# A two-layer graph network on one core: the fills of the first stage started at once and its weights loaded last, the middle stage given kept edge rows, a shorter norm and its carries ahead

## The chip, the cores and the metric

The kernel runs on one core of a Trainium2 chip. The metric is the device time of one execution in microseconds (us). TensorE is written PE, VectorE DVE, ScalarE ACT, GpSimd POOL and SyncE SP. SP, ACT and POOL each issue DMAs on a queue of their own; in the profile they are q1 (SP), q10 (ACT) and q0 (POOL, indirect gathers and scatters).

## The reference

A graph of 3125 nodes (64 features) and 103125 edges, sorted by destination. `x` goes through two layers, each added to it:

```
h = relu(layernorm(x))
x = x + L0(h)      # q,k,v = h@W+b; score = exp(clip(k[src].q[dst]/8)); wv = segsum(v*score)/(segsum(score)+1)
                   # h' = h@Wf + bf + (wv@Wo + bo);  L0 = h' + layernorm(h')*gamma + beta
h = relu(layernorm(x))
x = x + L1(h)      # per edge: wk, wv = mlp2(edge_attr_64); k, v = tensor_product(h[dst], edge_attr_9, w, C)
                   # softmax over edges of q[src].k; segment sum of v*alpha; @W_out + h@W_self; batch norm over nodes
```

`edge_attr_9` (the spherical rows, nine numbers per edge) enters only the second layer.

## The kernel before

The edges are cut into 808 tiles of 128, taken four at a time: 202 supertiles. Five stages follow one another, each a block or two in which every engine has an instruction stream written out by hand, with semaphores between them and a barrier of all engines at a block's end:

1. **First stage** (lines 293 to 739). A first block loads `dst`, `src` and `x`, normalizes `x` and finds out whether the edges are sorted (`near`, `down`, `unsorted`). A second block would sort them and is passed over here. A third block reads the edge rows back in tiles (`dst_r`, `src_r`, semaphore `rows_in`), transposes them, counts for each node where its edges begin (`tile_rows` gathers on POOL, `inner_n` on DVE), projects q, k, v (`kvq`), writes the tables `q0_tab` and `kv0_tab`, fills `q0_edge` (26 MB) with zeros in 32 DMAs (`fills`, at most four in flight) and then lets POOL scatter each node's q row to the first edge of that node (25 indirect DMAs, line 621). Seven rows `qfirst`, gathered by POOL from `q0_tab`, are written last by SP (line 548). The scatter must wait until all fills have landed (`filled`) and until the begins are known (`start_ready`).
2. **First edge stage** (802 to 1003): 202 supertiles of attention sums, and the edge weights of the second layer.
3. **Middle stage** (1066 to 1395): sums that run over tile borders are carried (`lrows`, `last`, `full`, `cshift`, `crows`, `carry0_tab`, `car`), the layer's output and norm are computed in four groups of node columns (`update(g)`), `h1_tab` and `q1_tab` are written, q is scattered to `q1_edge` (`q1n`, line 1125), the first tiles of `xg` are gathered. In the same stage the spherical rows (`sh_rows`, 3.6 MB) are loaded, split (`sh_halves`, `sh_parts`) and stored by component.
4. **Second edge stage** (1395 to 1830): 202 supertiles of tensor products. For each, POOL gathers four `xg` tiles of `h1_tab` and multiplies k by q (`times_q`).
5. **Last stage**: carries, output projection, batch norm, store.

Waits that matter here: `put_carry` on POOL needs `crows` from ACT; `car` is loaded by SP when all seven carries are put; DVE's `present` needs the own rows (`own_got_a`, `own_got_b`), its `average` needs `car`; `update(g)` needs `average(g)` through PE and ACT; POOL's scatter of a group needs `q_out` of that group. POOL takes its instructions in the order written, so the seven `qfirst` gathers stand behind the 26 `tile_rows` gathers and ahead of the scatter.

Of the kernel before, what the change touches and what calls it, by code (L numbers as in the profile page):

```python
# [16 lines left out]
F32 = mybir.dt.float32  # L17
# [104 lines left out]
def gnn(nc, x, src, dst, ea64, ea9, Wq0, bq0, Wk0, bk0, Wv0, bv0, Wo0, bo0, Wf0, bf0, g0, be0,  # L122
# [12 lines left out]
    with ctx:  # L135
# [60 lines left out]
        RING = 4  # L196
# [23 lines left out]

        ph = ExitStack()
        with ph:
            def tsb(name, shape, dt=F32):
# [5 lines left out]
            padi = tsb("padi", [1, EP - E + P], I32)  # L229
# [15 lines left out]
            tile_rows = tsb("tile_rows", [P, NJ + 1, P], I32)  # L245
            start_n = tsb("start_n", [NP, NJ])
# [4 lines left out]
            kvq = tsb("kvq", [NP, NJ, 3 * D])  # L251
# [3 lines left out]
            x_in, lin, rows_in, pad_set, zero_set = sem("x_in"), sem("lin"), sem("rows_in"), sem("pad_set"), sem("zero_set")  # L255
            consts, poolc, dstep, rows_cast = sem("consts"), sem("poolc"), sem("dstep1"), sem("rows_cast")
            tpose, tpose_out, last_mm = sem("tpose"), sem("tpose_out"), sem("last_mm")
            var1, std1, h_ready, w2z = sem("var1"), sem("std1"), sem("h_ready"), sem("w2z")
            hT_mm, hT_out, proj_mm, proj_out, tabs = (sem("hT_mm"), sem("hT_out"), sem("proj_mm"),
                                                      sem("proj_out"), sem("tabs"))  # L260
            filled = [sem(f"filled{k}") for k in range(4)]
            tiles_ready, tiles_got, start_ready = sem("tiles_ready"), sem("tiles_got"), sem("start_ready")
            q0_put = sem("q0_put")
            q_scat, first_set, first_got, first_put = sem("q_scat"), sem("first_set"), sem("first_got"), sem("first_put")
            w0_in = sem("w0_in")
            into_ready, into_mm, dst16_set, dst16_out, mask_zero, mask_set, mask_out = (sem("into_ready"), sem("into_mm"), sem("dst16_set"), sem("dst16_out"), sem("mask_zero"),
                                                                   sem("mask_set"), sem("mask_out"))
# [4 lines left out]
            n_groups = [(0, 2)] + [(a, min(a + 5, NJ + 1)) for a in range(2, NJ + 1, 5)]  # L272
# [3 lines left out]
            near = tsb("near", [P, 2, NTE], I32)  # L276
# [24 lines left out]
            with nc.Block() as block:  # L301
                @block.sync
                def _(sp):
# [3 lines left out]
                    for a, b in even(0, NP):  # L307
                        sp.dma_start(xs[a:b, :, :], x.rearrange("(p j) d -> p j d", j=NJ)[a:b]).then_inc(x_in, 16)
# [1698 lines left out]
```

## Time and profile before

| what | us |
| --- | --- |
| median of 3 runs (3427.87 to 3428.89) | 3428.14 |
| the profiled execution | 3427.73 |
| its span (first to last instruction) | 3426.0 |
| first stage, 0 to 158.9 | 158.9 |
| first edge stage, 158.9 to 1224.9 | 1066.0 |
| middle stage, 1224.9 to 1371.7 | 146.8 |
| second edge stage, 1371.7 to 3301.4 | 1929.7 |
| last stage, 3301.4 to 3426.0 | 124.6 |

The profiled execution's time is its span and 1.73 us around it. A stage begins where its first engine starts after the barrier. An engine's share of a stage says little by itself: the rows below name, for each wait, what ended it.

### The profile page before, as it was taken

Reading aid. Unit: us, or ns where it says so; the run is one execution under the profiler, and the core shown is the slowest. Engines: PE = TensorE matmul, PEld = TensorE weight load, DVE = VectorE, ACT = ScalarE, POOL = GpSimd, SP = SyncE. Lnnn points to the kernel's source line nnn. Section 1 sums busy time; section 2 is a strip of 40 time slices with the busy share of each in tenths; the row PEclk is TensorE's granted clock in tenths of the full one; section 3 lists DMA queues with packets and bytes.
Section 4 is the critical chain, followed back from the end, with each engine's and each line's share of the span. In section 5 each row is a group of like instructions: output and inputs, shape, how many; then the busy total and the mean of one; then the engine's idle time right before and its main releaser. Section 6 shows DMA issues by size and latency. Waiting matters only on the chain. (4 is left out here: it accounts for less than half of the span.)

```text
span 3426.0 us, 84186 instructions
## 1 busy us (share of the span) xinstructions
PE 3082.6 (90%) x23119; PEld 2878.2 (84%) x23119; DVE 2736.1 (80%) x4974; ACT 1975.9 (58%) x4762; POOL 2385.2 (70%) x1997
## 2 busy tenths in 40 slices
PE   2099999999999943899999999999999999999964
PEld 1088888888888842799999999999999999999953
DVE  5366666666666643899999999999999999999953
ACT  1033333333333331788888888888888888888830
POOL 3577777777777755577777777777777777777630
PEclk9599999999999965899999999999999999999975
DMA  7599999999999962777777777777777777777721
GB/s 297 164 272 279 281 277 281 277 281 278 281 279 281 275 204 70 194 215 213 214 215 216 215 216 216 216 217 213 214 215 216 215 216 216 216 216 214 219 83 36
DMA packets 807557, 763.44 MB, mean 223 GB/s; under 512 B 399265, under 2 KB 668032, under 8 KB 806734
## 3 DMA queue, kind: packets, MB, share of 16 engines
q1 hardware_dynamic: 630826, 641.34, 62.0%
q0 software_dynamic: 56640, 87.65, 11.9%
q10 hardware_dynamic: 120030, 33.79, 4.5%
q8 instruction: 21, 0.34, 0.0%
q14 instruction: 40, 0.32, 0.0%
HBM read 471.62 MB, written 291.76 MB: 223 GB/s over the span
## 5 line engine op out<-in xcount | busy, mean ns | idle before, releaser
L1513 POOL DMA_INDIRECT xg<-h_tab,src_i x792 | 1133.0, 1431 | 220.5 <-issue 192.0
L809 POOL DMA_INDIRECT kv<-kv_tab,src_i x808 | 799.4, 989 | 246.1 <-issue 245.2
L1573 PE MATMUL bank<-C_hi,z_hi 128*128 128x256 f32 x4040 | 657.5, 293 | 0.1
L1573 PE MATMUL bank<-C_lo,z_hi 128*128 128x256 f32 x4040 | 603.8, 279 | 0.0
L1573 PEld LDWEIGHTS bank<-C_hi,z_hi 128*128 128x128 f32 x4040 | 530.6, 189 | 1.1 <-issue 0.3
L1573 PEld LDWEIGHTS bank<-C_lo,z_hi 128*128 128x128 f32 x4040 | 530.6, 188 | 0.0
L933 DVE TENSOR_TENSOR wsb<-bank,b 128x512 f32<-128x512 f32 x404 | 279.4, 691 | 297.4 <-PE bank L997 297.3
L1573 PE MATMUL bank<-C_hi,z_lo 128*128 128x256 f32 x3232 | 510.4, 280 | 0.0
L1625 ACT ACTIVATE z_hi<-z 128x1024 fp32r<-128x1024 f32 x404 | 426.5, 1056 | 142.1 <-PE bank L1573 137.8
L1730 DVE TENSOR_TENSOR z_lo<-z,z_hi 128x1024 fp32r<-128x1024 f32 x404 | 492.5, 1219 | 4.0 <-ACT z_hi L1625 3.9
L1523 POOL TENSOR_TENSOR kq<-kvs,q_of 128x512 f32<-128x512 f32 x202 | 261.8, 1296 | 310.8 <-DVE kvs L1751 310.8
L997 PE MATMUL bank<-W,hid 128*128 128x256 f32 x1616 | 446.6, 399 | 3.0 <-DVE wsb L933 2.0
L1573 PEld LDWEIGHTS bank<-C_hi,z_lo 128*128 128x128 f32 x3232 | 435.6, 188 | 0.0
L997 PEld LDWEIGHTS bank<-W,hid 128*128 128x128 f32 x1616 | 274.9, 190 | 93.4 <-DVE wsb L933 64.9
L1616 ACT ACTIVATE xT<-bank 64x256 f32<-64x256 f32 x808 | 306.3, 379 | 57.9 <-PE bank L1549 48.6
L867 ACT ACTIVATE hid<-bank,b 128x512 f32<-128x512 f32 x202 | 138.8, 687 | 331.0 <-PE bank L987 331.0
L1642 ACT ACTIVATE same<-drow,dst_e 128x128 f32<-128x128 int16 x808 | 259.0, 391 | 5.1
L1712 DVE TENSOR_TENSOR z<-bank,xT 128x512 f32<-128x512 f32 x404 | 256.5, 671 | 0.0
L1751 DVE TENSOR_TENSOR kvs<-win,bank 128x512 f32<-128x512 f32 x404 | 252.0, 659 | 1.9 <-PE bank L1573 1.9
L1703 DVE TENSOR_TENSOR z<-xT,sh 128x1024 f32<-128x1024 f32 x202 | 246.3, 1219 | 3.4 <-DMA sh<-sh_tab 3.4
L1601 PE MATMUL bank<-va,same 128*128 128x136 f32 x1616 | 229.6, 285 | 0.9 <-ACT rowt L1679 0.9
L957 PEld LDWEIGHTS bank<-feat,same 128*128 128x128 f32 x1616 | 212.0, 192 | 10.4
(259 smaller groups left out, 5203.6 us busy)
## 6 DMA issues: line engine op xcount, KB each, us to landing
w_tab<-wsb SPq DMA_DIRECT2D x202, 512.0 KB, 3.5
sh<-sh_tab SPq DMA_DIRECT2D x404, 256.0 KB
win<-w_tab SPq DMA_DIRECT2D x202, 512.0 KB, 4.7
sum_edge<-rowt SPq DMA_DIRECT2D x202, 288.0 KB, 3.7
q_edge<-zq SPq DMA_DIRECT2D x202, 256.0 KB
qs<-q_edge SPq DMA_DIRECT2D x202, 256.0 KB
sum_edge<-rows ACTq DMA_DIRECT2D x202, 136.0 KB
qs<-q_edge SPq DMA_DIRECT2D x202, 128.0 KB
```

The costliest lines, as they stand in the source:

```text
L809: pool.indirect_dma_start(kv[b][:, q, :], None, kv0_tab, bass.IndirectOffsetOnAxis(ap=src_i[:, i * Q + q:i * Q + q + 1], axis=0))\
L933: dve.tensor_tensor(wsb[b][:, 2 * half:2 * half + 2, :], bank[6][:, :].rearrange("p (q o) -> p q o", q=2), bcast(b2[:, :], 1, 2), ALU.add) ...
L997: ins = nc.tensor.matmul(bank[6][:, r * 2 * O1:(r + 1) * 2 * O1], hid[b % 2][:, 2 * half + r, :], W2[:, :], start=True, stop=True)
L1513: pool.indirect_dma_start(xg[b][:, q, :], None, h1_tab, bass.IndirectOffsetOnAxis(ap=src_i[:, i * Q + q:i * Q + q + 1], axis=0))\
L1523: pool.tensor_tensor(kq[:, :].rearrange("p (q o) -> p q o", q=Q), kvs[b][:, :, 0:O1], q_of[b % 2][:, :].rearrange("p (q o) -> p q o", q=Q) ...
L1573: ins = nc.tensor.matmul(bank[6 + q // 2][:, (q % 2) * 2 * O1:(q % 2 + 1) * 2 * O1], zt[b % 2][:, c, e], ct[:, c, :], start=(n == 0), stop ...
L1616: ins = nc.scalar.activation(of_half(xT[b % 2][f, :], r), bank[0][g, 0:2 * P].rearrange("p (h e) -> p h e", e=P), ACT.Copy)
L1625: nc.scalar.activation(z_hi[b % 2][:, 2 * k:2 * k + 2, :], z[b % 2][:, 2 * k:2 * k + 2, :], ACT.Copy).then_inc(hi_out, 1)
L1642: ins = nc.scalar.activation(same[b][:, q, :], drow[b % 2][:, q * P:(q + 1) * P], ACT.Square, bias=dst_e[:, bass.ds(i * Q + q, 1)], scale= ...
L1712: dve.tensor_tensor(z[b % 2][:, 2 + c, :], bank[SH_BANK + c][:, :], xT[b % 2][:, :], ALU.mult)\
L1730: dve.tensor_tensor(z_lo[b % 2][:, c, :], z[b % 2][:, c, :], z_hi[b % 2][:, c, :].bitcast(F32), ALU.subtract).then_inc(lo_out, 1)
L1751: dve.tensor_tensor(kvs[b][:, 2 * half:2 * half + 2, :], wsb[b % 2][:, 2 * half:2 * half + 2, :], bank[6 + half][:, :].rearrange("p (q o) ...
```

## The change

First stage:
- three of the 32 fills start as soon as the zero tile is set, and five more after `near` has come; the weights (27 DMAs of `loads`), which ACT issued at the end of the first block, are issued by SP after the last fill of the third block; the stores of `q0_tab` and `kv0_tab` move from ACT's queue into SP's, after fill 18 and fill 20.
- `relu` of the normalized `x` goes from DVE to ACT; PE turns `dst` and takes each tile's last row before it turns `src`; the begins are computed in 13 groups of two instead of six groups; `tiles_got` becomes two semaphores, for 16 and 10 gathers.
- `qfirst` is stored by two DMAs instead of seven. `padi`, `near` and `down` become views of other tiles, which makes room for `sh_rows`.

Kept spherical rows: `sh_rows` is allocated ahead of the first stage, loaded by SP there (after the weights), and lives until the middle stage ends.

Middle stage:
- `lrows` comes by two DMAs instead of seven (in the last stage too), `qf` is stored by two.
- ACT sets its Sqrt table first and splits `sh_rows` group 0 ahead of `copy_last`.
- POOL gathers 8 own rows ahead of the carries instead of 14; `own_got_a` counts 12. The zeroing of `q1n` moves from POOL to DVE. `EARLY_X` is 1: 4 `xg` gathers instead of 16 stand at the end, the other 12 move to the start of the second edge stage.
- SP waits for `car` to land before it stores the split rows; the zeros of `carry1_tab` (9 DMAs) go from ahead of the first `h1_tab` store to ahead of the last.
- `update(g)`: the mean's scaling goes into the centring (`scalar_tensor_tensor`), the variance's into ACT's Sqrt (scale and bias), the `beta` addition is done once on all of `xs` before the groups, and the last max and multiplication are one instruction: 15 DVE instructions where there were 21.

The semaphores of the first stage are freed with those of the first edge stage: three clears on POOL there instead of one.

```diff
@@ first stage, first block
+                    sp.wait_ge(pad_set, 1)
+                    for k in range(AT_ONCE):
+                        sp.dma_start(*fills[k]).then_inc(filled[k % 4], 16)
                     sp.wait_ge(near_in, 32)
-                    for k in range(6):
+                    for k in range(AT_ONCE, EARLY_FILLS):
...
-                    for a, b in loads:
-                        act.dma_start(a, b).then_inc(W_SEM, 16)
@@ first stage, third block, SP
-                    for k in range(6, len(fills)):
+                    for k in range(EARLY_FILLS, len(fills)):
                         sp.wait_ge(filled[k % 4], 16 * (k // 4))
                         sp.dma_start(*fills[k]).then_inc(filled[k % 4], 16)
+                        if k == Q0_AT:
+                            sp.wait_ge(proj_out, len(pj_groups))
+                            for a, b in even(0, NP):
+                                sp.dma_start(q0_tab[0:N, :].rearrange("(p j) d -> p j d", j=NJ)[a:b],
+                                             kvq[a:b, :, 2 * D:3 * D]).then_inc(q0_put, 16)
+                        if k == KV0_AT:
...
+                    for a, b in loads:
+                        sp.dma_start(a, b).then_inc(W_SEM, 16)
                     sp.wait_ge(tabs, 48)
...
+                        load_sh_rows(ea9)
@@ middle stage, POOL
-                    get_own(pool, own, sum0_edge, own_got_a, 0, OWN_A)
+                    get_own(pool, own, sum0_edge, own_got_a, 0, 8)
                     put_carry(pool, crows, carry0_tab, c_out, c_put)
+                    get_own(pool, own, sum0_edge, own_got_a, 8, OWN_A)
                     get_own(pool, own, sum0_edge, own_got_b, OWN_A, NJ)
-                    pool.wait_ge(sh_parts_set, 1)
-                    pool.wait_ge(sh_split_set, 1)
-                    pool.memset(q1n, 0.0).then_inc(q1_zero, 1)
...
-                    for i in range(RING):
+                    for i in range(EARLY_X):
@@ middle stage, SP
                     sp.dma_start(car[:, :, :], carry0_tab.rearrange("(p j) d -> p j d", j=NJ)).then_inc(car_got, 16)
+                    sp.wait_ge(car_got, 16)
@@ middle stage, DVE
+                    step(dve.tensor_tensor(xs[:, :, :], xs[:, :, :], bcast(be0b[:, :], 1, NJ), ALU.add))
...
+                        def centre(src_ap, n):
+                            step(dve.tensor_reduce(st[:, 0, a:b], src_ap, AX.X, ALU.add))
+                            step(dve.scalar_tensor_tensor(c, bcast(st[:, 0, a:b], 2, D), -1.0 / D, src_ap, ALU.mult, ALU.add))
+                            step(dve.tensor_tensor(sq[:, 0:b - a, :], c, c, ALU.mult))
+                            dve.tensor_reduce(st[:, 1, a:b], sq[:, 0:b - a, :], AX.X, ALU.add).then_inc(var3, 1)
+                            dve.wait_ge(std3, 2 * g + n)
+                            step(dve.reciprocal(st[:, 3, a:b], st[:, 2, a:b]))
...
+                    dve.memset(q1n, 0.0).then_inc(q1_zero, 1)
```

SP's stream in the third block of the first stage, from the last fills on, before (`qfirst` is what is stored last):

```order
L540 DMA q_edge<-zrow 128x1600 x3
L540 DMA q_edge<-zrow 128x1664
L540 DMA q_edge<-zrow 128x1600 x3
L548 DMA q_edge<-qfirst 128x64 x6
L548 DMA q_edge<-qfirst 40x64
L534 UNCONDITIONAL_BRANCH
```

The same engine and place now, from fill 17 on (`q_tab` and `kv_tab` are the tables of q, k and v, `WfA` the first of the 27 weights):

```order
L558 DMA q_edge<-zrow 128x1600 x2
L562 DMA q_tab<-kvq 2800x1x64
L562 DMA q_tab<-kvq 325x1x64
L558 DMA q_edge<-zrow 128x1600
L558 DMA q_edge<-zrow 128x1664
L566 DMA kv_tab<-kvq 2800x1x128
L566 DMA kv_tab<-kvq 325x1x128
L558 DMA q_edge<-zrow 128x1600 x3
...
L569 DMA WfA<-in_L_gnn_Wf 64x64
```

The table stores, the weights and, behind them, the four loads of `sh_rows` now stand in the queue that carries the fills.

POOL's stream from the start of the middle stage into the second edge stage, before (`own` are the own rows, `sh_rows` in line 1120 is `q1n`):

```order
L1053 DMA own<-sum_edge,last_i 128x68 x14
L1059 DMA carry_tab<-crows,into_i 3200x68 x7
L1053 DMA own<-sum_edge,last_i 128x68 x11
L1120 MEMSET sh_rows 128x3200
L1125 DMA q_edge<-sh_rows,start_i 103424x128 x25
L1130 DMA qf<-q_tab,first_i 128x128 x6
L1130 DMA qf<-q_tab,first_i 40x128
L1137 DMA xg<-h_tab,src_i 128x64 x16
...
L1513 DMA xg<-h_tab,src_i 128x64 x8
L1523 TENSOR_TENSOR kq<-kvs,q_of 128x512
```

The same engine and place now:

```order
L1100 DMA own<-sum_edge,last_i 128x68 x8
L1106 DMA carry_tab<-crows,into_i 3200x68 x7
L1100 DMA own<-sum_edge,last_i 128x68 x17
L1169 DMA q_edge<-sh_rows,start_i 103424x128 x25
L1174 DMA qf<-q_tab,first_i 128x128 x6
L1174 DMA qf<-q_tab,first_i 40x128
L1181 DMA xg<-h_tab,src_i 128x64 x4
...
L1564 DMA xg<-h_tab,src_i 128x64 x20
L1574 TENSOR_TENSOR kq<-kvs,q_of 128x512
```

Six own gathers moved from ahead of the carries to behind them, the memset is gone from the stream, and 12 `xg` gathers moved past the barrier, ahead of the first `times_q`.

ACT's first instructions of the middle stage, before:

```order
L1039 ACTIVATE last<-bank 68x512
L1039 ACTIVATE last<-bank 68x296
L1267 ACTIVATE crows<-bank 128x68 x6
L1267 ACTIVATE crows<-bank 40x68
L1272 ACTIVATE sh_halves<-sh_rows 128x2048
L1272 ACTIVATE sh_halves<-sh_rows 74x2048
```

And now (`warm` is one number, its Sqrt brings the table):

```order
L1300 ACT_TABLE_LOAD
L1300 ACTIVATE warm<-ident 1x1
L1296 ACTIVATE sh_halves<-sh_rows 128x2048
L1086 ACTIVATE last<-bank 68x512
L1086 ACTIVATE last<-bank 68x296
L1305 ACTIVATE crows<-bank 128x68 x6
L1305 ACTIVATE crows<-bank 40x68
L1296 ACTIVATE sh_halves<-sh_rows 74x2048
```

A table load and the first split now stand ahead of the copies that the carries begin with.

## Rows read from the trace of the kernel before

**Rows 1.** Busy time in the five stages; columns as the first row says.

```profile
core 0: us, PE busy (x) PEld busy (x) DVE busy (x) ACT busy (x) POOL busy (x), PEclk, DMA share, GB/s
0.00:158.90 158.90, 21.16 (x102) 15.54 (x102) 67.30 (x163) 14.14 (x28) 69.23 (x80) 0.72 0.65 231
158.90:1224.90 1066.00, 1051.59 (x6868) 929.12 (x6868) 707.96 (x1616) 340.59 (x1011) 799.91 (x809) 0.99 0.98 276
1224.90:1371.70 146.80, 49.11 (x214) 41.70 (x214) 62.67 (x114) 35.27 (x56) 87.10 (x81) 0.50 0.44 126
1371.70:3301.40 1929.70, 1909.20 (x15756) 1854.75 (x15756) 1852.04 (x3036) 1570.76 (x3637) 1394.81 (x995) 0.99 0.76 212
```

**Rows 2.** Timeline, 0 to 46: start, us, engine, line, operation [idle before, releaser].

```profile
23.85 0.16 DVE L371 CAST unsorted<-bank 128x1 int32<-128x1 f32 x1 [0.74 <-PE bank L378]
37.10 0.36 ACTq L329 DMA_DIRECT2D be1b<-in_L_gnn_beta  x1
45.12 0.56 DVE L631 CAST rows_f<-dst_r 128x768 f32<-128x768 int32 x1 [21.12 <-DMA src_r<-src_tab]
```

**Rows 3.** DMA queues from 46 to 106: packets, MB, share of 16 engines.

```profile
q1 hardware_dynamic: 3731, 21.44, 89.4%
q0 software_dynamic: 832, 1.71, 7.3%
q10 hardware_dynamic: 2673, 0.72, 5.3%
```

**Rows 4.** The same view from 106 to 116.

```profile
q10 hardware_dynamic: 4273, 1.84, 77.4%
```

**Rows 5.** Timeline, 45 to 160.

```profile
67.75 33.36 ACTq L584 DMA_DIRECT2D q_tab<-kvq  x2
108.71 1.81 DVE L663 COPY qn<-kvq 125x1600 f32<-125x1600 f32 x1
109.70 0.94 POOL L613 DMA_INDIRECT qfirst<-q_tab,first_i  x1 [18.04 <-DMA q_tab<-kvq]
121.47 1.03 POOL L621 DMA_INDIRECT q_edge<-qn,start_i  x1 [0.30 <-issue]
154.39 3.16 SPq L548 DMA_DIRECT2D q_edge<-qfirst  x7
```

**Rows 6.** Timeline of the middle stage.

```profile
1234.62 0.35 ACT L1267 ACTIVATE crows<-bank 128x68 f32<-128x68 f32 x2 [3.13 <-PE bank L1203]
1239.44 3.85 ACT L1272 ACTIVATE sh_halves<-sh_rows 128x2048 fp32r<-128x2048 f32 x1 [2.59 <-DMA sh_rows<-in_edge_attr]
1251.07 3.79 DVE L1349 TENSOR_TENSOR sh_halves<-sh_rows,sh_halves 74x2048 fp32r<-74x2048 f32 x1 [3.92 <-ACT sh_halves L1272]
1252.10 4.09 POOL L1059 DMA_INDIRECT carry_tab<-crows,into_i  x1 [0.30 <-issue]
1264.71 0.58 DVE L1364 TENSOR_TENSOR own<-own,car 125x408 f32<-125x408 f32 x1 [8.75 <-DMA car<-carry_tab]
1272.47 1.85 DVE L206 TENSOR_SCALAR st<-st 125x6 f32<-125x6 f32 x1
1322.31 0.36 DVE L1382 TENSOR_SCALAR cen<-cen 125x384 f32<-125x384 f32 x1
```

**Rows 7.** All transfers of the tile own, 1224 to 1330.

```profile
DMA to landing us min/median/max: 3.7/6.7/13.1
```

**Rows 8.** Middle stage by line: shapes, count, busy us, mean ns, idle before.

```profile
L210 DVE TENSOR_SCALAR st<-st 125x6 f32<-125x6 f32 (+1 forms) x8 | 1.4, 171 | 0.3
L1378 DVE TENSOR_TENSOR cen<-cen,be0b 125x384 f32<-125x384 f32 (+1 forms) x4 | 2.3, 575 | 0.1
L1137 POOL DMA_INDIRECT xg<-h_tab,src_i x16 | 15.1, 947 | 4.9 <-issue 4.9
```

**Rows 9.** POOL in the second edge stage: the first `times_q`.

```profile
1400.56 1.30 POOL L1523 TENSOR_TENSOR kq<-kvs,q_of 128x512 f32<-128x512 f32 x1 [16.59 <-DVE kvs L1751]
```

**Rows 10.** POOL in the last stage: the first carry.

```profile
3332.08 1.02 POOL L1059 DMA_INDIRECT carry_tab<-crows,into_i  x1 [1.91 <-ACT crows L1896]
```

More of the change, by code:

```diff
@@ L218, in roots @@
             nc.scalar.activation(st[:, 2, :], st[:, 1, :], ACT.Sqrt).then_inc(std_ready, 1)
+        sh_ph = ExitStack()
+        sh_rows = [sb(f"sh_rows{g}", [P, ST, S], F32, sh_ph) for g in range(2)]
+        sh_groups = [(0, P), (P, NST)]
+        LEFT = NST - P
+        TAIL = E - (NST - 1) * ST
         ph = ExitStack()
@@ L559, in _, with take_rows @@
                         act.dma_start(rows[0:NT - 6 * P, 6, :], tab[6 * P:NT, :]).then_inc(rows_in, 16)
-                    for n in range(2):
+                    nc.scalar.activation(cen[:, :, :], cen[:, :, :], ACT.Relu).then_inc(h_ready, 1)
+                    def take_rows(n):
                         for half in range(2):
@@ L627, in _ @@
                     step = Chain(dve, dstep)
+                    dve.memset(sh_rows[1][64:LEFT, TAIL:ST, :], 0.0).then_inc(sh_padded, 1)
                     dve.wait_ge(rows_in, 64)
@@ L638, in _ @@
                     dve.tensor_copy(first_i[0:NT - 6 * P, 6:7], dst_r[0:NT - 6 * P, 6, 0:1]).then_inc(first_set, 1)
[L639 to L641 removed]
+                    dve.wait_ge(tpose_out, 4)
                     dve.wait_ge(consts, 4)
@@ L701, in _, with turn_rows @@
                     pe.wait_ge(consts, 4)
-                    for n in range(2):
+                    def turn_rows(n):
                         pe.wait_ge(rows_cast, 2 * n + 2)
@@ L1089, in gnn @@
             tab_q, q1_scat, qf_got, qf_put = sem("tab_q"), sem("q1_scat"), sem("qf_got"), sem("qf_put")
-            sh_groups = [(0, P), (P, NST)]
-            LEFT = NST - P
-            sh_rows = [sb(f"sh_rows{g}", [P, ST, S], F32, ph) for g in range(2)]
             sh_parts = [sb(f"sh_parts{g}", [P, 5, ST], F32, ph) for g in range(2)]
@@ L1268, in _ @@
                                  .then_inc(c_out, 1)
-                    for g, (first, end) in enumerate(sh_groups):
-                        n = end - first
-                        act.wait_ge((sh_rows_in0, sh_rows_in1)[g], (16, 48)[g])
-                        nc.scalar.activation(sh_split[g][0:n, 0:4, :],
-                                             sh_rows[g][0:n, :, 4:S - 1].rearrange("p e c -> p c e"),
-                                             ACT.Copy).then_inc(sh_split_hi, 1)
+                    take_hi(1)
                     for g, (first, end) in enumerate(sh_groups):
@@ L1338, in _ @@
                     step = Chain(dve, d3)
-                    dve.memset(sh_rows[1][64:LEFT, TAIL:ST, :], 0.0).then_inc(sh_padded, 1)
+                    dve.memset(eps[:, :], LN_EPS).then_inc(eps_set, 1)
                     for k in range(2):
```

186 lines of the change are left out of this document (106 added, 80 removed).

## Prediction

> **What bounds the kernel now.** I read the busy times by stage first. In the two edge stages PE is busy 1051.6 of 1066.0 us and 1909.2 of 1929.7 us at a granted clock of 0.99 (2.4 GHz) [rows 1]. Nothing in the change touches what PE does there, so 2996 of 3426 us stay as they are, but for their first microseconds. The other three stages have no busy engine: in the first, POOL and DVE are busy under half the time; in the middle one POOL has 87 and DVE 63 of 147 us, at 0.50 (1.2 GHz) [rows 1]. They are chains, and I followed each by its timeline.
>
> First stage. ACT's last weight issue ends at 37.46, while DVE's last instruction of that block ended at 24.01; the barrier waits for ACT, and the edge rows land 7.66 us after it, at 45.12 [rows 2]. Then SP's queue takes 89.4% of the 16 engines for 60 us with 21.44 MB, 26 fills of 0.82 MB: 53.6/26 = 2.06 us each; the gathers take 7.3% (4.4 us), ACT's queue 5.3% (3.2 us, the `q0_tab` store) [rows 3]. That store was issued from 67.75 on and needed 33.36 us to issue beside the fills; POOL waited 18.04 us for it, until 109.70, for the seven `qfirst` gathers, and scattered only from 121.47 on [rows 5]. SP stored `qfirst` from 154.39, 3.16 us for seven issues [rows 5]; the stage ends at 158.9.
>
> Middle stage. The carries start behind 14 own gathers, though `crows` stood ready from 1234.97 (1234.62 + 0.35); `car` lands at 1264.71, ending DVE's 8.75 us wait; the fourth group's norm ends at 1322.67 (1322.31 + 0.36) [rows 6]; the last scatter, seven `qf` and 16 `xg` gathers follow on POOL, the 16 at (15.1 + 4.9)/16 = 1.25 us apiece [rows 8].
>
> **First stage after.** Without the weights the first block ends with DVE, at 24.01, or with SP, whose fill 7 waits for fill 3. Fills 0 to 2 take 3 x 2.06 = 6.2 us beside `near`'s load and can delay it by no more. With the same 7.66 us the rows land at about 32.5 (31.7 if only DVE counts; 38 if `near` comes the full 6.2 us later). Eight fills take 16.5 us and are through by then. What remains in the queue ahead of the last landing: 24 fills x 2.06 = 49.4; gathers 4.4; `q0_tab` 3.5; `kv0_tab`, which in 106 to 116 had 77.4% of ten us [rows 4], 7 with what ran after; sum 64.3, so the fills land at 97. The scatter needs the begins too: DVE's copy of `qn` ended at 110.52 (108.71 + 1.81) [rows 5], but behind the late `rows_in`. By the same steps, with the 26 gathers at 1.25 on POOL as the longest, I put it at 88 to 90: it hides under the fills. The seven `qfirst` gathers (8.8 us) lie there too, once `q0_tab` goes out with the fills rather than against them. I take 99 for the first scatter (2 us from landing to POOL). From 121.47 to 158.9 the rest of the stage took 37.4 us. Two stores instead of seven save five issues at 3.16/7 = 0.45 us, 2.2; DVE's work on C and the mask, which waits for the weights, now falls beside the scatter; I let it hold POOL up by 1.7, about one 1.81 us copy. End: 99 + 37.4 - 2.2 + 1.7 = 136, a **gain of 22 us**, 17 to 26.
>
> The weights (27 issues of 0.7 us on SP, from about 90) land at 110 and `sh_rows`, 3.7 MB or some 9 us at that rate, by 131: under the scatter, which ends at 132. Were they not, the stage would grow by what sticks out. Three clears instead of one at the edge stage's end: 0.3 us lost (0 to 2).
>
> **Middle stage after.** ACT takes a table load and a split of 3.85 us [rows 6] first; the last rows it copies come by two DMAs instead of seven, but still through PE, so `copy_last` begins at 1230.3, where it was: no change. Eight own gathers at 1.25 end at 1235.1, just when `crows` begins: no wait. So POOL's seven carries start 8.1 us earlier. They are slowed by DVE as before (one took 4.09 beside a DVE subtraction of 3.79 [rows 6], where its neighbours took about 1): I take 7 x 1.27 + 6 = 15, as the 14.2 of before, and an end at 1250. The last four own gathers of group a are issued by 1255, land 3.7 us later in the shortest case [rows 7], at 1258, and `present` costs 1.2: `average(0)` begins at 1259 instead of 1264.7, **5.7 us** earlier (2 to 8; own rows at the median landing of 6.7 [rows 7] take 3).
>
> `update(g)` drops four `tensor_scalar` of 0.17, one addition of 0.575 [rows 8], one max of 0.36 [rows 6], six gaps of 0.03: 1.8, in four groups 7.2. A group's instructions follow one another, so all of it is on the path. The first `tensor_scalar` once took 1.85 instead of 0.17 beside POOL's memset [rows 6], which is gone from there: 1.7. Less 0.5 for rows of `own_got_b` that may come late: **8.4 us** (5 to 9). The addition of `beta` on all 1600 columns costs 1.8, as the copy of that size [rows 5], and the memset of `q1n` on DVE some 2.8; both lie ahead of 1250, where DVE waits. If they did not, 4.6 would be lost.
>
> POOL ends 12 `xg` gathers sooner: 12 x 1.25 = **15.0 us** [rows 8]. The nine zero stores stand ahead of the last `h1_tab` store; queue idle, they issue in some 5 us while DVE still computes: 0, at worst 1.5. Sum: 5.7 + 8.4 + 15.0 = **29.1 us** (25 to 33).
>
> The 12 gathers come back in the next stage, ahead of the first `times_q`, for which POOL waited 16.59 us, until 1400.56 [rows 9], 28.9 us after the stage's start. Twenty gathers take 25 us. They fit, but PE turns the second tile 6 us after the start, and its rows now land at about 8: 0.7 lost (0 to 2).
>
> **Last stage.** `lrows` by two issues: five fewer, 1.7 saved, at most the 1.91 us that POOL waited for `crows` [rows 10].
>
> A rule that bears on the moves to DVE is in the Trainium skill, page "SBUF — State Buffer", section "Who interferes with whom": a DVE instruction with two SBUF inputs contends with a GpSimd instruction that reads SBUF, one with at most one input outside the two-port modes doesn't, and whoever is first blocks the other for its whole length. By it the addition of `beta` would lock POOL out for 1.8 us more and the memset would not; the 4.09 us row agrees with it.
>
> **Rivals.** (A) as above. (B) The table stores in SP's queue hold up the fills, as a store of that kind needed 33.36 us to issue [rows 5]: fills land 30 us later, at 127; ending then at 164 the stage gains nothing: 3376 + 30 = 3406. Against it: that store was slow beside fills in another queue; in one queue it comes in its turn. (C) DVE holds POOL back in the middle stage: the `beta` addition, both subtractions and the memset (1.8 + 3.8 + 3.8 + 2.8 = 12.2 us) now all fall on the carries, where about 6 us did: c. 6 us later, plus 2 on the own rows: 3384. For it: the 4.09 us row. Against: DVE may issue some before the first carry, and a gap between them lets one through. (D) The 12 gathers come back whole, since PE can't turn the next tiles without them: 15 us, 3391. Against it: 16.59 us idle [rows 9]. (E) Slower: POOL loses its lead in the second edge stage and becomes its bound. It is busy 1394.8 of 1929.7 us [rows 1], 6.9 of 9.55 a supertile, 1.2 more in four issue gaps, which leaves 1.45. To eat 52 us each of the 202 supertiles must grow by 0.26 us, so POOL's part must grow by 1.7; nothing in the change lengthens it, only its start. (F) The change does nothing in the first stage, because something other than the weights holds the rows: 3398; against it, DVE stood idle 21.12 us until 45.12 [rows 2].
>
> **How the numbers follow.** 22 + 29.1 - 0.3 - 0.7 + 1.7 = 51.8. The span goes from 3426.0 to 3374.2; with the 1.73 us around it the profiled execution takes 3375.9, before 3427.73. The median of before is 0.4 above its profiled one, so I predict **3376 us**. Chances: A 0.64, B 0.10, C 0.13, D 0.05, F 0.04, E 0.04. The bounds of the terms, not all at their ends together, give A 3366 to 3384; the range goes to 3392, which takes in C and D and leaves out B, E, F and the ends of A, 0.2 in all. A change of 0.2% (6.9 us) is about what a measurement of this kernel can tell from none: faster 0.94, same 0.02, slower 0.04.
>
> **What would show it.** Right: in the first stage the rows land near 32, the fills at 97, the scatter begins near 99 and the next stage at 136; in the middle stage the first carry is at 1235 relative to a stage start of 1224.9, `average(0)` at +34, the last norm's end at +84, the stage 118 long; the edge stages 1066 and 1930. Wrong: SP's issue of the table stores takes tens of microseconds (B); carries of 3 to 4 us each (C); the first `times_q` later than +29 us (D); POOL's waits for `kvs` gone from the second edge stage (E); the rows still landing near 45 (F).

## The result, and the profile after

The changed kernel takes 3387.45 us (median of three runs, 3386.84 to 3392.52), before 3428.14: a ratio of 0.9885, 95% interval 0.9865 to 0.9904, 40.7 us less. The forecast was 3376 with a range of 3366 to 3392. The way and the range hold; the size was forecast at 52 us. The main case's own bounds, 3366 to 3384, were missed by 3.5 us.

The same view of the stages as [rows 1], of the changed kernel:

```profile
core 0: us, PE busy (x) PEld busy (x) DVE busy (x) ACT busy (x) POOL busy (x), PEclk, DMA share, GB/s
0.00:140.90 140.90, 19.93 (x102) 14.74 (x102) 69.37 (x170) 15.55 (x29) 66.66 (x80) 0.70 0.83 287
140.90:1211.80 1070.90, 1056.26 (x6868) 933.22 (x6868) 708.09 (x1616) 340.08 (x1012) 799.82 (x809) 0.99 0.97 275
1211.80:1336.10 124.30, 49.19 (x214) 41.69 (x214) 56.95 (x92) 35.64 (x57) 74.93 (x68) 0.50 0.39 116
1336.10:3268.20 1932.10, 1907.78 (x15756) 1854.50 (x15756) 1851.70 (x3036) 1572.22 (x3637) 1407.26 (x1006) 0.99 0.75 212
```

The span is 3390.8, 35.2 less than 3426.0; by stages, with what was forecast:

| stage | before | after | gain | forecast |
| --- | --- | --- | --- | --- |
| first | 158.9 | 140.9 | 18.0 | 22 (17 to 26) |
| first edge | 1066.0 | 1070.9 | -4.9 | -0.3 |
| middle | 146.8 | 124.3 | 22.5 | 29.1 (25 to 33) |
| second edge | 1929.7 | 1932.1 | -2.4 | -0.7 |
| last | 124.6 | 122.6 | 2.0 | 1.7 |

This profiled execution, 3392.52 us, is the slowest of the three; the others are 5.1 and 5.7 us shorter. No trace of them is kept; the fifth experiment shows another execution without most of the first edge stage's 4.9 us.

First stage, timeline of the changed kernel (rows of before: [rows 2, 5]):

```profile
34.91 0.56 DVE L675 CAST rows_f<-dst_r 128x768 f32<-128x768 int32 x1 [4.64 <-DMA src_r<-src_tab]
56.54 7.42 SPq L562 DMA_DIRECT2D q_tab<-kvq  x2
65.80 8.98 SPq L566 DMA_DIRECT2D kv_tab<-kvq  x2
76.82 0.94 POOL L656 DMA_INDIRECT qfirst<-q_tab,first_i  x1 [0.30 <-issue]
103.55 1.03 POOL L664 DMA_INDIRECT q_edge<-qn,start_i  x1 [18.32 <-DMA q_edge<-zrow]
134.90 0.97 POOL L664 DMA_INDIRECT q_edge<-qn,start_i  x1 [0.30 <-issue]
137.09 0.43 SPq L591 DMA_DIRECT2D q_edge<-qfirst  x1
140.92 0.53 POOL L859 MEMSET zq<- 128x512 f32 x1 [5.05 <-POOLq L552]
```

The rows land at 34.9 instead of 45.1, the `qfirst` gathers run at 76.8 instead of 109.7 without a wait, and what the scatter waits for at 103.55 is the last fill and nothing else: POOL had been idle 18.32 us for it.

Middle stage, timeline of the changed kernel (it starts at 1211.8; before: [rows 6]):

```profile
1220.55 1.82 DVE L1382 TENSOR_TENSOR xs<-xs,be0b 125x1600 f32<-125x1600 f32 x1
1220.83 2.36 POOL L1100 DMA_INDIRECT own<-sum_edge,last_i  x1 [0.30 <-issue]
1222.41 3.84 DVE L1386 TENSOR_TENSOR sh_halves<-sh_rows,sh_halves 128x2048 fp32r<-128x2048 f32 x1
1223.49 3.52 POOL L1100 DMA_INDIRECT own<-sum_edge,last_i  x1 [0.30 <-ACT crows L1305]
1226.95 3.84 DVE L1386 TENSOR_TENSOR sh_halves<-sh_rows,sh_halves 74x2048 fp32r<-74x2048 f32 x1 [0.71 <-ACT sh_halves L1296]
1227.32 4.31 POOL L1106 DMA_INDIRECT carry_tab<-crows,into_i  x1 [0.30 <-issue]
1232.62 2.73 DVE L1433 MEMSET sh_rows<- 128x3200 f32 x1 [1.82 <-ACT sh_parts L1313]
1233.23 0.97 POOL L1106 DMA_INDIRECT carry_tab<-crows,into_i  x1 [0.30 <-issue]
1247.05 0.58 DVE L1401 TENSOR_TENSOR own<-own,car 125x408 f32<-125x408 f32 x1
1260.74 0.94 POOL L1100 DMA_INDIRECT own<-sum_edge,last_i  x1 [0.30 <-issue]
1269.22 0.65 DVE L1396 TENSOR_TENSOR own<-own,has 125x476 f32<-125x476 f32 x1 [6.09 <-DMA own<-sum_edge,last_i]
1302.48 0.56 DVE L1428 SCALAR_TENSOR_TENSOR cen<-cen,st 125x384 f32<-125x384 f32 x1
```

From the stage's start `average(0)` comes at +35.3 (1247.05) instead of +39.8, and the fourth norm ends at +91.2 (1302.48 + 0.56) instead of +97.8. Between them lies a new wait: 6.09 us ahead of the third group, for own rows whose last gather POOL started at 1260.74. From the fourth norm's end to the stage's end it is 33.1 us instead of 49.0: the 15.0 us of the 12 gathers and 0.9 more. So the 22.5 us are 4.5 + 2.0 + 16.0. The first carry, at +15.5, waits behind slow own gathers: up to the end of the carries four POOL instructions began beside a DVE instruction with two inputs; one took 1.82 (beside the scan, not shown), the others 2.36, 3.52 and 4.31, each to some 0.8 us past the DVE instruction's end. Beside the memset a carry took 0.97.

Second edge stage, PE's turns of `xg` and the first `times_q`, changed kernel (the stage starts at 1336.1):

```profile
1344.63 0.69 PE L1600 MATMUL bank<-ident,xg 128*128 128x128 f32 x2 [4.68 <-DMA xg<-h_tab,src_i]
1351.17 0.69 PE L1600 MATMUL bank<-ident,xg 128*128 128x128 f32 x2 [5.00 <-DMA xg<-h_tab,src_i]
1367.73 1.29 POOL L1574 TENSOR_TENSOR kq<-kvs,q_of 128x512 f32<-128x512 f32 x1 [4.95 <-DVE kvs L1802]
```

The second and the third turn now both wait for gathers, and the first `times_q` is at +31.6 instead of +28.9 [rows 9].

### The profile page after: what moved, and what is told of

The parts are those of the page before. It is cut to its first block and busy times, and to the rows that moved or that the text cites. A ratio compares the mean times of both kernels' runs of the same rounds, so it can differ in the third digit from the quotient of the medians.

```text
span 3390.8 us, 84168 instructions
## 1 busy us (share of the span) xinstructions
PE 3084.2 (91%) x23119; PEld 2881.2 (85%) x23119; DVE 2732.2 (81%) x4959; ACT 1978.6 (58%) x4764; POOL 2382.3 (70%) x1996
## 3 DMA queue, kind: packets, MB, share of 16 engines
q0 software_dynamic: 56640, 87.65, 12.2%
## 5 line engine op out<-in xcount | busy, mean ns | idle before, releaser
L1564 POOL DMA_INDIRECT xg<-h_tab,src_i x804 | 1145.6, 1425 | 221.3 <-issue 198.3
L1574 POOL TENSOR_TENSOR kq<-kvs,q_of 128x512 f32<-128x512 f32 x202 | 261.7, 1295 | 299.1 <-DVE kvs L1802 299.1
```

Of the source, the lines that this page charges most:

```text
L1564: pool.indirect_dma_start(xg[b][:, q, :], None, h1_tab, bass.IndirectOffsetOnAxis(ap=src_i[:, i * Q + q:i * Q + q + 1], axis=0))\
L1574: pool.tensor_tensor(kq[:, :].rearrange("p (q o) -> p q o", q=Q), kvs[b][:, :, 0:O1], q_of[b % 2][:, :].rearrange("p (q o) -> p q o", q=Q) ...
```

## The experiments

Each is an edit of the changed kernel. Stage lengths are of the profiled execution; the medians are of four runs, the ratios against seven runs of the kernel before on the same chip. The ratios' intervals are some 11 us wide and overlap for most of the edits, so differences of a few microseconds are read from the stages of one profile each.

**1. Own rows counted apart.** The 13 late own gathers on two semaphores:

```diff
-                    get_own(pool, own, sum0_edge, own_got_b, OWN_A, NJ)
+                    get_own(pool, own, sum0_edge, own_got_b, OWN_A, 19)
+                    get_own(pool, own, sum0_edge, own_got_c, 19, NJ)
...
-                            dve.wait_ge(own_got_b, 16 * (NJ - OWN_A))
+                            dve.wait_ge(own_got_b if b <= 19 else own_got_c, 16 * (19 - OWN_A if b <= 19 else NJ - 19))
```

> The changed kernel with the 13 own gathers behind the first 12 counted on two semaphores (7 for the third group of columns, 6 for the fourth) instead of one. Theory W (in the middle stage DVE's 6.09 us wait before the third group is for the last own gather, of which the third group needs none): the wait falls to under 1 us, the fourth group's norm ends 5 to 6 us sooner, the middle stage goes from 124 to about 118.5 us, 3382 in all against 3387.5. Rival (DVE would wait there anyway, for the third group's own rows): under 1 us gained, 3387.

Measured: 3383.44 (3381.32 to 3385.54), ratio 0.9875 [0.9858, 0.9891]; the middle stage 119.1 against 124.3. DVE's rows of the averages and present, with the experiment's middle stage starting at 1208.8:

```profile
1244.25 0.58 DVE L1403 TENSOR_TENSOR own<-own,car 125x408 f32<-125x408 f32 x1
1261.12 0.66 DVE L1398 TENSOR_TENSOR own<-own,has 125x476 f32<-125x476 f32 x1 [0.69 <-DMA own<-sum_edge,last_i]
```

The wait is 0.69 instead of 6.09, `average(0)` stands where it stood (+35.4), and the stage is 5.2 us shorter. The wait was for the fourth group's rows, which the third does not use: theory W. The 0.69 that is left is for the third group's own rows, whose last gather POOL had started at 1249.19: it landed 11.9 us later, while SP's stores of the split rows held the engines of the DMAs (a share of 1.0 from 1248 to 1260).

**2. Fourteen own gathers ahead of the carries.**

```diff
-                    get_own(pool, own, sum0_edge, own_got_a, 0, 8)
+                    get_own(pool, own, sum0_edge, own_got_a, 0, 14)
                     put_carry(pool, crows, carry0_tab, c_out, c_put)
-                    get_own(pool, own, sum0_edge, own_got_a, 8, OWN_A)
...
-            OWN_A = 12
+            OWN_A = 14
```

> The changed kernel with 14 own gathers ahead of the carries, as in the kernel before, and 11 behind. Theory W (the reordering's gain on the carries is paid back by the later own rows of the third group): carries start 7 us later, average(0) about 5 us later, but the wait before the third group falls from 6 us to 1 to 3; the time is within 3 us of 3387.5. Rival (the reordering is worth what it was forecast to be, 5.7 us): 3393.

Measured: 3391.39 (3390.63 to 3391.87), ratio 0.9898 [0.9881, 0.9914]; the middle stage 127.3. Its rows on DVE (stage start 1207.4):

```profile
1248.67 0.58 DVE L1400 TENSOR_TENSOR own<-own,car 125x408 f32<-125x408 f32 x1 [12.57 <-DMA car<-carry_tab]
1267.86 0.66 DVE L1395 TENSOR_TENSOR own<-own,has 125x476 f32<-125x476 f32 x1 [3.08 <-DMA own<-sum_edge,last_i]
```

`average(0)` is at +41.3, 6.0 later than in the changed kernel; the third group waits 3.08 instead of 6.09. So the reordering is worth 6 us where it acts and 3.0 at the stage's end; half comes back as the later own rows. Theory W gave the time as within 3 us of 3387.5, the rival 3393: it lies between them. The experiment also shows `average(0)` without the reordering: 1.5 us later than before the change (+39.8). POOL's instructions up to the carries' end lose 8.6 us there beside DVE's, where they lost 6.2 before.

**3. The addition of beta behind the memset.**

```diff
                     dve.sem_inc(shift_ready, 1)
-                    step(dve.tensor_tensor(xs[:, :, :], xs[:, :, :], bcast(be0b[:, :], 1, NJ), ALU.add))
...
                     dve.memset(q1n, 0.0).then_inc(q1_zero, 1)
+                    step(dve.tensor_tensor(xs[:, :, :], xs[:, :, :], bcast(be0b[:, :], 1, NJ), ALU.add))
```

> The changed kernel with the addition of beta to all of xs moved on DVE from ahead of the two subtractions to behind the memset of q1n, where DVE has 10 us of waiting. Theory P (a DVE instruction with two inputs holds POOL's indirect DMAs up for its own length): the own gather that took 2.36 us beside it takes 0.94, the subtractions come 1.8 us sooner and hold up two POOL instructions as before; the carries end 1.5 to 2 us sooner and so does average(0); 3385.7. Rival (those gathers are slow for another reason, the addition is no part of it): own gathers and carries as long as before, 3387.5 plus or minus 0.5.

Measured: 3390.94 (3389.35 to 3391.3), ratio 0.9896 [0.9879, 0.9912]; the middle stage 126.5, `average(0)` at +37.8: slower by 2.2 us, which neither expected. Timeline of DVE and POOL there:

```profile
1230.17 2.73 DVE L1432 MEMSET sh_rows<- 128x3200 f32 x1 [1.80 <-ACT sh_parts L1313]
1230.77 4.64 POOL L1106 DMA_INDIRECT carry_tab<-crows,into_i  x1 [0.30 <-issue]
1232.82 1.76 DVE L1433 TENSOR_TENSOR xs<-xs,be0b 125x1600 f32<-125x1600 f32 x1
```

A carry that began beside the memset, with the addition directly behind it, ended 0.8 us after the addition's end and took 4.64 us; in the changed kernel, where DVE waits behind its memset, one took 0.97. The addition holds POOL at either of its two places, and here the memset's time counted as well.

**4. All 16 `xg` gathers early again.**

```diff
-        RING, EARLY_X = 4, 1
+        RING, EARLY_X = 4, 4
```

> The changed kernel with EARLY_X back at 4: 16 xg gathers at the end of the middle stage, none at the start of the second edge stage. If the 12 gathers are hidden there but for the 2.6 us by which the first times_q came later: the middle stage 15 us longer, the second edge stage 2 to 3 shorter, 3400. If they come back whole (case D): 3387. If they are wholly hidden: 3402.5.

Measured: 3400.56 (3400.31 to 3401.21), ratio 0.9926 [0.9909, 0.9942]: 13.1 above the changed kernel's median. The middle stage 140.3, 16.0 longer; the second edge stage 1927.0, 5.1 shorter. PE's turns there and the first `times_q` (stage start 1349.2):

```profile
1354.71 0.66 PE L1600 MATMUL bank<-ident,xg 128*128 128x128 f32 x2 [1.69 <-DVE z_last L1771]
1360.31 0.66 PE L1600 MATMUL bank<-ident,xg 128*128 128x128 f32 x2 [3.22 <-DVE z_last L1771]
1376.44 1.30 POOL L1574 TENSOR_TENSOR kq<-kvs,q_of 128x512 f32<-128x512 f32 x1 [14.54 <-DVE kvs L1802]
```

With the rows there, the second turn stands at +5.5 and the third at +11.1, behind DVE alone; in the changed kernel they stand at +8.5 and +15.1, behind DMAs. The first `times_q` is at +27.3 against +31.6: 4.3 us of the 16 come back by it, 5.1 by the stage's length, neither none nor all. Without the 12 gathers the stage is 2.7 us shorter than before the change; no run shows what shortened it.

**5. The changed kernel again.**

> The changed kernel unaltered. Its first profiled execution took 3392.5 us and the two others 3386.8 and 3387.5; in the profiled one the first edge stage took 4.9 us longer than before, 2.5 of them ahead of its first store and 2.5 at its last supertile, and at both places the granted clock was at 0.5 for some 5 us longer. Theory C (the clock's steps come at other places from one execution to the next): the first edge stage takes 1066 to 1071 us in this profile, and the time differs from 3387.5 as that does. Rival (the change itself makes the stage 4.9 us longer): 1070.9 again, and 3392.

Measured: 3389.08 (3387.0 to 3390.2), ratio 0.9888 [0.9872, 0.9905]. Stages 141.5, 1067.3, 124.2, 1933.1, 122.4. The first edge stage's 4.9 us belong to the one execution: the same kernel took 1067.3 here. In the profile first shown they are lost at two places; its windows (columns as in the view of the stages) are

```profile
140.90:151.10 10.20, 4.07 (x19) 3.59 (x19) 1.38 (x2) 1.16 (x5) 7.85 (x9) 0.50 0.85 227
151.10:156.00 4.90, 4.90 (x21) 4.43 (x20) 1.98 (x6) 2.41 (x5) 3.68 (x5) 0.50 0.72 197
156.00:162.00 6.00, 5.99 (x35) 5.15 (x36) 3.63 (x9) 1.41 (x5) 4.47 (x6) 0.99 0.42 123
1200.90:1206.60 5.70, 5.14 (x20) 4.59 (x20) 0.69 (x1) 0.79 (x2) 0.00 (x0) 0.50 0.46 161
```

and of the kernel before, at the same places

```profile
158.90:169.10 10.20, 4.62 (x21) 4.14 (x22) 1.38 (x2) 1.16 (x5) 7.87 (x9) 0.50 0.88 235
169.10:175.00 5.90, 5.62 (x35) 4.79 (x35) 3.12 (x8) 3.33 (x7) 4.38 (x6) 1.00 0.71 175
1210.00:1219.00 9.00, 7.55 (x44) 6.17 (x42) 4.72 (x11) 1.91 (x5) 0.00 (x0) 1.00 0.59 203
```

Before, the granted clock stood at 1.00 from 10.2 us after the stage's start; in this execution it stayed at 0.50 (1.2 GHz) for 5 us more while PE was busy throughout, and ACT's copy of a supertile's sums comes 2.5 us later in the first 200 of the 202 supertiles, counted from the stage's start. At the end the clock fell to 0.50 at 1200.9, ahead of the last supertile's matmuls, 20 of which took 5.14 us; that is the other 2.5 us. In the second profile the clock rises 12.7 us after the start and falls only when PE has ended. In the twelve profiles of the experiments the stage took 1065.9 to 1067.5 us with the rise at +10.3 to +13.0.

**6. The weights on ACT again.**

```diff
                     roots(act, st, var1, std1, 1)
+                    for a, b in loads:
+                        act.dma_start(a, b).then_inc(W_SEM, 16)
...
-                    for a, b in loads:
-                        sp.dma_start(a, b).then_inc(W_SEM, 16)
```

> The changed kernel with the weights' 27 DMAs back on ACT, at the end of the first block. Theory (the barrier behind those issues holds the edge rows, and the fills with them): the rows land near 45 instead of 34.9, the fills near 113, the scatter begins near 113, 3397. Rival (F, the rows and the scatter hang on something else, or the fills already under way make up for it): scatter still within 3 us of 103.5, 3388.

Measured: 3400.27 (3396.42 to 3401.59), ratio 0.9920 [0.9904, 0.9937]. First stage 151.4, 10.4 more than in the changed kernel:

```profile
46.01 0.56 DVE L675 CAST rows_f<-dst_r 128x768 f32<-128x768 int32 x1 [2.22 <-DMA src_r<-src_tab]
114.58 1.03 POOL L664 DMA_INDIRECT q_edge<-qn,start_i  x1 [18.00 <-DMA q_edge<-zrow]
```

The rows come 11.1 us later and the scatter 11.0: over half of the first stage's gain hangs on the weights' place. Rival F falls.

**7. The table stores on ACT's queue again.** `q0_tab` and `kv0_tab` go back to where they stood before, behind ACT's last copy of the projection:

```diff
-                        if k == Q0_AT:
-                            sp.wait_ge(proj_out, len(pj_groups))
...
+                    act.wait_ge(proj_out, len(pj_groups))
+                    for a, b in even(0, NP):
+                        act.dma_start(q0_tab[0:N, :].rearrange("(p j) d -> p j d", j=NJ)[a:b], kvq[a:b, :, 2 * D:3 * D])\
+                           .then_inc(q0_put, 16)
...
```

> The changed kernel with the stores of q0_tab and kv0_tab back on ACT's queue. Theory Q (a store of a table takes its engine time wherever it is issued, and beside the fills it is served in turn with them): issue 30 us or more, q0_tab landed near 90, the qfirst gathers end near 100, and kv0_tab takes its share of the engines ahead of the last fill as now or behind it: scatter at 99 to 106, 3384 to 3390. Rival (it was the move into SP's queue that freed POOL early): qfirst and scatter 15 us later or more, 3402.

Measured: 3388.68 (3388.04 to 3389.04), ratio 0.9889 [0.9872, 0.9905], first stage 140.8: no difference.

```profile
55.94 32.63 ACTq L624 DMA_DIRECT2D q_tab<-kvq  x2
93.18 1.56 POOL L654 DMA_INDIRECT qfirst<-q_tab,first_i  x1 [17.43 <-DMA q_tab<-kvq]
102.89 1.03 POOL L662 DMA_INDIRECT q_edge<-qn,start_i  x1 [0.30 <-issue]
```

The DMA queues there from 93 to 97 (packets, MB, share of 16 engines):

```profile
q10 hardware_dynamic: 1943, 0.99, 91.1%
q1 hardware_dynamic: 252, 0.05, 6.5%
```

The issue takes 32.63 us, where it took 33.36 before, and POOL waits 17.43 us for it; the scatter then begins directly behind the seventh `qfirst` gather and waits for nothing else. The fills were through some 10 us earlier: SP issued the last one by 83.1 instead of 95.3, and from 93 to 97 its queue moved 0.05 MB, where one fill is 0.82. So the two kernels reach the same scatter by different waits, the changed one by the fills (103.55), this one by `q0_tab` and POOL's gathers (102.89). The move of the stores frees POOL and delays the fills by as much; that the two ends meet is chance.

**8. `kv0_tab` behind the last fill.**

```diff
-            AT_ONCE, EARLY_FILLS, Q0_AT, KV0_AT, GOT_A = 3, 8, 18, 20, 16
+            AT_ONCE, EARLY_FILLS, Q0_AT, KV0_AT, GOT_A = 3, 8, 18, 31, 16
```

> The changed kernel with the store of kv0_tab behind the last fill instead of behind fill 20. Theory Q: its 7 to 9 us leave the queue ahead of the last fill; the scatter begins at 95 to 97 instead of 103.5, everything behind it that is on SP lies under the scatter, 3380. Rival (the begins or the weights hold the stage's end once the fills are sooner): the scatter begins sooner but the stage ends within 2 us of 140.9, 3386.

Measured: 3384.80 (3384.54 to 3387.22), ratio 0.9880 [0.9863, 0.9896]; first stage 138.0.

```profile
97.72 1.03 POOL L664 DMA_INDIRECT q_edge<-qn,start_i  x1 [11.92 <-DMA q_edge<-zrow]
129.06 0.97 POOL L664 DMA_INDIRECT q_edge<-qn,start_i  x1 [0.30 <-issue]
135.09 0.43 SPq L591 DMA_DIRECT2D q_edge<-qfirst  x1
```

The scatter begins 5.8 us sooner, but the stage ends only 2.9 sooner: from the last scatter's start to SP's store, which waits for its landing, it is 6.0 us instead of 2.2 (137.09 - 134.90), with the engines taken by the loads of `sh_rows` and the store of the mask (a share of 1.04 in 122 to 128 and 0.57 in 129.0 to 135.1; in the changed kernel 0.09 in 134.9 to 137.1). SP issued `sh_rows` 3.5 us later than in the changed kernel, the scatter came 5.8 sooner: what was hidden under the scatter now comes out behind it. The 3380 of theory Q was missed, and the stage's end moved by more than the rival's 2 us.

**9. The norm as before.** On the kernel of experiment 1, `update(g)` with the 21 instructions that the kernel before had, the addition of beta in each group:

```diff
-                            step(dve.scalar_tensor_tensor(c, bcast(st[:, 0, a:b], 2, D), -1.0 / D, src_ap, ALU.mult, ALU.add))
...
+                        layer_norm(dve, step, h, c, sq[:, 0:b - a, :], st[:, :, a:b], var3, std3, 2 * g + 1)
+                        step(dve.tensor_tensor(c, c, bcast(g0b[:, :], 1, b - a), ALU.mult))
+                        step(dve.tensor_tensor(c, c, bcast(be0b[:, :], 1, b - a), ALU.add))
...
```

> The kernel with the own rows counted apart, but with the norm as it was before: 21 instructions a group, beta added in each group, the variance scaled on DVE. Theory L (every instruction dropped from a group was on the path): the four norms end 7.2 us later counted from average(0), the fourth at +52 instead of +45; since the addition of beta ahead of the subtractions is gone, average(0) comes about 1.5 us sooner; the middle stage 125 us against 119.1, 3389 against 3383.4. Rival (the shorter norm is hidden behind the waits for ACT and for own rows): the middle stage 118 to 120, 3383.

Measured: 3389.51 (3389.12 to 3390.88), ratio 0.9889 [0.9872, 0.9905]; the middle stage 124.1 against 119.1. From `average(0)` to the fourth norm's end 57.1 us (1242.34 to 1299.48) against 50.6 in experiment 1 (1244.25 to 1294.86): the shorter norm is worth 6.5 us there, and `average(0)` is 1.5 us sooner without the addition (+33.9). Theory L, with 6.5 for its 7.2; the lengths that it gave, 52 and 45 us, were both 5 to 6 too short.

**10. Beta in the first edge stage.** On the kernel of experiment 1, the addition at the head of DVE's stream one stage earlier:

```diff
-                    step(dve.tensor_tensor(xs[:, :, :], xs[:, :, :], bcast(be0b[:, :], 1, NJ), ALU.add))
...
                 def _(dve):
+                    dve.tensor_tensor(xs[:, :, :], xs[:, :, :], bcast(be0b[:, :], 1, NJ), ALU.add)
                     def build(it, i, b):
```

> The kernel with the own rows counted apart, the addition of beta to xs moved out of the middle stage to the start of DVE's stream in the first edge stage, where DVE waits some 20 us for PE. Theory P (a DVE instruction with two inputs in SBUF holds POOL's indirect DMAs up for its own length): the own gather that took 2.36 us beside it is gone, two slow POOL instructions of 3.4 to 4.4 us beside the two subtractions remain, the carries end 1.5 to 2 us sooner; the middle stage 117.3 instead of 119.1, the first edge stage unchanged. Rival (the addition is not what holds POOL): 119.1, as average(0) at +35.3.

Measured: 3382.74 (3379.88 to 3385.9), ratio 0.9865 [0.9849, 0.9882], not to be told from experiment 1; the middle stage 119.4, the first edge stage 1065.9. `average(0)` came at +33.9, 1.5 us sooner as theory P has it, but the third group then waited 2.65 us for its own rows, where it had waited 0.69:

```profile
1260.95 0.66 DVE L1398 TENSOR_TENSOR own<-own,has 125x476 f32<-125x476 f32 x1 [2.65 <-DMA own<-sum_edge,last_i]
```

That is at +52.7, where experiment 1 had +52.3, and 12.9 us after POOL had started the last of these seven gathers (1248.07). From 1245 to 1261 SP's queue, with the stores of the split rows, had 91.7% of the engines' time. So the landing of the own rows sets the third group, not `average(0)`; that the stores are what holds it is argued from these shares, and no run moved them.

**11. Fewer early fills.**

```diff
-            AT_ONCE, EARLY_FILLS, Q0_AT, KV0_AT, GOT_A = 3, 8, 18, 20, 16
+            AT_ONCE, EARLY_FILLS, Q0_AT, KV0_AT, GOT_A = 0, 6, 18, 20, 16
```

> The changed kernel with no fill ahead of near and six instead of eight in the first block, as before. Theory Q (the engines are taken throughout, so each fill of 2.06 us that starts earlier brings the last landing as much nearer, less what it delays the edge rows): rows land 1 to 3 us sooner than at 34.9, 26 fills remain instead of 24, the scatter begins at 105 to 107 instead of 103.5, 3390. Rival (the fills ahead delay the rows by as much as they save): 103.5, 3388.

Measured: 3390.03 (3389.21 to 3392.4), ratio 0.9891 [0.9874, 0.9907]; first stage 142.7. The rows land at 32.2 (2.7 sooner) and the scatter begins at 105.0 (1.4 later): two fills more, 4.1 us, less the 2.7. The two early fills are worth 1.4 us by the profile, too little for the time of a run to tell.

**12. Together.** Own rows on four semaphores (8, 4, 7, 6), beta in the first edge stage, `kv0_tab` last.

```diff
-                        if b <= OWN_A:
-                            dve.wait_ge(own_got_a, 16 * OWN_A)
...
+                        dve.wait_ge(own_got[0], 16 * 8)
+                        if g > 0:
+                            dve.wait_ge(own_got[g], 16 * (0, 4, 7, 6)[g])
```

> The changed kernel with the own rows counted on four semaphores, one a group of columns (8, 4, 7 and 6 gathers), the addition of beta in the first edge stage, and kv0_tab stored behind the last fill. If the three gains add up: the first stage 138 (3 less), the middle stage 115 to 117 (5.2 less for the third group's rows, 1.5 to 2 for beta, up to 2 for the first group that need not wait for the second's rows), 3377 to 3380 against 3387.5 to 3389. Rival (POOL's carries set average(0), the gains overlap): middle stage 118 to 119, 3382.

Measured: 3382.05 (3381.61 to 3383.04), ratio 0.9866 [0.9849, 0.9882]: the fastest median here by a hair, 5.4 us below the changed kernel's; neither the sum of the gains (3377 to 3380) nor the rival's middle stage (118 to 119) came. The first stage is 137.3, the middle one 121.6, longer than in experiment 1:

```profile
1225.01 2.73 DVE L1433 MEMSET sh_rows<- 128x3200 f32 x1 [1.83 <-ACT sh_parts L1316]
1225.57 3.43 POOL L1107 DMA_INDIRECT carry_tab<-crows,into_i  x1 [0.30 <-issue]
1227.65 0.52 DVE L1396 TENSOR_TENSOR own<-own,has 125x408 f32<-125x408 f32 x1
1239.39 0.65 DVE L1396 TENSOR_TENSOR own<-own,has 125x408 f32<-125x408 f32 x1 [11.22 <-DMA own<-sum_edge,last_i]
```

`present(0)`, let go early, follows directly behind the memset, and a carry beside the two takes 3.43: the pattern of experiment 3, which cost more than the early start could give, since `present(1)`, still ahead of `average(0)`, waits for the second group's rows as before. `average(0)` is at +35.9, and the third group waits 2.85 us for its own rows, at +54.9: these two make up the 2.5 us.

## Why the prediction came out as it did

**First stage: mechanism right, 22 forecast, 18.0 measured (17.4 in the second profile).** The barrier waited for ACT (experiment 6: 10.4 us), the scatter now waits for the fills, and the seven gathers lie under them. The move of the table stores gained nothing by itself (experiment 7), the two early fills 1.4 to 1.7 (experiment 11); some 6 us of the 18.0 no run tries apart, of which the two stores of `qfirst` in place of seven are 2.2 by the rows. Two sizes were off. The rows land at 34.9 instead of 32.5: behind the barrier the loads now share the engines with fills (experiment 11, with two fills fewer: 32.2). And the queue ahead of the last landing took 68.6 us to the scatter (34.9 to 103.55) where 66.5 was reckoned. Which term was short stays open: `kv0_tab`, reckoned at 7, was worth 5.8 (experiment 8), and in the last 13.5 us ahead of the scatter the engines' share was 0.85. From the scatter to the stage's end, 36.9 by the forecast, it took 37.4. (The forecast end of 136 is in itself a gain of 22.9; 22 went into the sum.)

**The table stores** were counted for their engine time, and experiment 8 bears that out (5.8 us for `kv0_tab`, where 7 was reckoned). That they would hold the fills up for 30 us (B) did not happen: SP's issues took 7.42 and 8.98 us.

**Middle stage: the failed step is "Less 0.5 for rows of `own_got_b` that may come late".** It measured 6.1 us, and experiments 1 and 2 pin it: one semaphore counted 13 gathers, the third group needs seven of them, and the reordering had put 17 gathers behind the carries instead of 11, these 13 last. The prediction's own numbers gave a wait of 0.2 to 3.2 us: 17 gathers x 1.25 us after 1250 end at 1271 and land 3.7 to 6.7 later [rows 7], at 1275 to 1278, while the first norm, which ended at 1283.9 before, would end at 1274.8 (5.7 and 3.5 sooner). The last landing then took 8.5 us (1260.74 to 1269.22): from 1245 to 1265 SP's queue, with the stores of the split rows, had 91.8% of the engines' time; the median landing of [rows 7] was too short for it, where the longest was 13.1. `average(0)` gained 4.5 instead of 5.7, and came that near by luck, since two misses offset each other: the first carry came at +15.5, not +10.2, as three own gathers ahead of it were slow too, and the carries, which then took 12 us and not 15, ended 2.4 us later than forecast; but the last own rows of group a landed 2.4 us after POOL had started them, where 3.7 was taken. The shorter norm is worth 6.5 where 7.2 was reckoned (experiment 9), and the 12 gathers gave 16.0 for 15.0 (experiment 4).

**The rule on DVE and POOL.** A POOL gather took 2.36 us beside the addition, a carry 0.97 beside the memset. This agrees with the rule of the Trainium skill, page "SBUF — State Buffer", section "Who interferes with whom", if POOL's indirect DMAs count as reading SBUF: two SBUF inputs against a GpSimd instruction that reads SBUF contend; one input at most, outside the two-port modes, does not. In experiments 3 and 12, with a two-input instruction directly behind the memset, POOL was held from the memset on.

Of rival C's 12.2 us 7.3 came (1.42 + 2.58 + 3.34 over the usual 0.94 and 0.97; nothing beside the memset), where the sum had 6; 4.0 of them fell on own gathers ahead of the carries, and one carry of seven was slow.

**Second edge stage: 0.7 forecast, 2.4 to 3.4 measured (1932.1 and 1933.1 against 1929.7).** That PE's second turn would wait was seen; that the third waits for its gathers too (5.00 us), was not. Rival D, all 15 us, is refuted by experiment 4: 4.3 to 5.1.

**First edge stage.** Its length in a single profile moves by up to 5 us with the places of the clock's steps; without this the stages sum to the median within a microsecond: 18.0 + 22.5 - 2.4 + 2.0 = 40.1 against 40.7. That the clock's steps fell unluckily by chance, and not by something in the change, is argued from the twelve profiles of the experiments; why they fall where they do stays open.

The range holds by its far end, which was drawn for C and D: what fell short was the own rows and the first stage, and neither rival came whole.

Rival E has nothing for it: POOL still waits for `kvs`, 299.1 us over the 202 tiles.

## What to carry to other kernels

When a chain is shortened, take each semaphore that counts a batch and ask which consumer needs which part of it: a batch that was always early becomes the next wait. Where the engines of the DMAs are taken throughout, a transfer ahead of the last one waited for delays that one (5.8 us for `kv0_tab`), and one that is moved out of its way lands later itself (`q0_tab` in experiment 7): ask for each of the two what waits for it. And a gain of a few microseconds is read by stages and from more than one profile, since the places of the clock's steps alone moved a stage by 4.9 us here.

## What the runs showed of the hardware

- An indirect DMA of POOL that began beside a DVE `tensor_tensor` with two inputs in SBUF ended some 0.8 us after it: 2.36 to 4.31 us in the changed kernel instead of 0.94 to 0.97. Beside a DVE memset alone 0.97; beside a memset with such an instruction directly behind, 4.64 and 3.43. Why the memset's time counts then is open: it was seen twice, and not tried apart.
- Two DMAs of a table, 0.80 MB in rows of 256 bytes, took 7.42 us to issue on SP, whose queue also carries the fills, and 32.63 us on ACT beside the fills.
- A scatter's last landing took 2.2 us with the engines nearly free (a share of 0.09 in 134.9 to 137.1) and 6.0 with them more taken (0.57 in 129.0 to 135.1, experiment 8). An own gather landed in 2.4 us ahead of the stores of the split rows (1243.40, changed kernel) and in 11.9 and 12.9 among them (experiments 1 and 10).
